# Moving a head's chain, the order of the projections and a rank buffer in a two-layer attention kernel

## The chip, the cores and the metric

One core of a Trainium2 chip runs the kernel. The metric is the time of one execution on the device, in microseconds (us). Five engines run their own instruction streams and meet through semaphores: TensorE (PE; its weight loads are shown as PEld), VectorE (DVE), ScalarE (ACT), GpSimd (POOL) and SyncE (SP), which here only issues DMA transfers. A line such as L1487 is a line of the kernel before.

## The reference

The input x is 8 batches of 1024 rows of 256 numbers. Two layers follow each other, each with a residual and a layer normalisation. The first is attention with 16 heads of width 16. Its weights are unusual: scores are exponentiated against the maximum of the *whole* row, all but a window of 64 around the diagonal are set to zero, and then a softmax runs over all 1024 columns, the zeros included:

```python
scores = jnp.einsum('bhqd,bhkd->bhqk', q, k) / math.sqrt(dh)
scores = jnp.exp(scores - jnp.max(scores, axis=-1, keepdims=True))
mask = (d <= half - 1) & (d >= -half)
scores = jnp.where(mask, scores, 0.0)
weights = jax.nn.softmax(scores, axis=-1)
out = jnp.einsum('bhqk,bhkd->bhqd', weights, v)
```

So every score is needed for the row maximum, but only the window's scores need their values. The second layer sends each row through three trees of 15 decisions, one each for queries, keys and values, to one of 16 small two-layer networks per tree, and runs ordinary attention on the results.

## The kernel before

The kernel has two parts. `window_attention` does the first layer, and sorts its result rows by the leaf that each tree picks; `leaf_attention` does the second. The change touches the first alone.

**Units and steps.** The first part works in units of one batch and one group of 8 heads: u = 2b + g, g = 0 (the even unit) and 1 (the odd one), 16 units. A unit has 64 steps: 8 heads of 8 query tiles of 128 rows. A step's own work is the row maximum of one tile. max(a, b) is computed as relu(a - b) + b: TensorE multiplies the queries with the *difference* of the two key halves (`p_diff`, L1046) and with the second key half (`p_half`, L1050), ScalarE makes relu of the first (`above`, L1170), VectorE adds the second and reduces to the maximum (L1487). Operands are kept in several bf16 parts that are stacked along the contraction: `q_stack`, `k_stack`, `d_stack`, one slot per head.

**A head's chain.** Each engine's stream is written out step by step, and everything beside the maxima hangs on a step number. A head h of a unit starts at step 8h, and its further work comes at lags from there, which run on into the next unit. Before the change: the window scores of the two halves of the rows at lags 29 and 31 (`WIN_LAGS`, `window_scores`, bank `p_win`), their exponentials at 30 and 32, the second exponential over both halves at 33, the products with the values at 35 (`weighted_values`, bank `p_pv`), the rows' totals on VectorE at 36, their transposes at 38 (`turn`) and the attention rows at 39 (`attention`). The weights lie in two buffers that heads take in turn.

**Row maxima.** For 2 heads at a time (16 steps), the maxima are transposed into a corner of `p_win` (L1035, at `MAX_AT` 18, 34, 50, 66), split into three bf16 rows (ScalarE L1174, VectorE L1499 `m_rest`, GpSimd L790 and L792) and written into `q_stack` by three DMAs that GpSimd issues (L799). The window product of an even head waits for these rows (`s_mrow`); that of each head waits for the corner to be free again (`s_mrest`, `s_go`).

**Jobs.** Other products go through one bank, `p_job`, as jobs that start at given steps (`JOBS`, `START`): two parts on TensorE in a step and the next, ScalarE and VectorE at step + 2, GpSimd at + 3. X transposes the next batch, V makes the values, S their sums, T transposes a unit's attention rows, O is the output product, R transposes normalised rows for the trees, K ranks the rows of a batch within their leaves (K0, in even units from batch 2 on). q0, q1, k0, k1 project queries and keys of the *next* unit in two halves of the rows each, and d0 makes the difference of the two key halves from a copy that k0 and k1 leave behind. For each of these five, VectorE leaves a remainder in the one buffer `rest`, and GpSimd makes the lower parts of it (L718 to L723). K0's third operation on VectorE (L1298) writes its table `row` into the same buffer `rest`, and so waits until GpSimd has done all parts.

**Loading the stacks.** When all five parts are out, SP loads the stacks of the next unit, head after head, six DMAs each (`load_stack`, L621):

```python
if h == 0:
    wait_alone(sp, s_parts, 5 * (u + 2))
    wait_alone(sp, s_twice, 5 * (u + 2))
wait_alone(sp, s_win, GH * u + h + 1)
wait_alone(sp, s_diff, STEPS * u + QT * (h + 1))
```

The first score product of a unit waits for head 0's six loads. The first projection of a unit, on ScalarE, waits until all eight stacks are loaded, as it overwrites what they are loaded from. T0 waits for the attention rows of all heads of the unit before (`s_att`).

GpSimd's stream also holds the scatters of normalised rows to their leaves (L222) and the paging of the leaves (`new_pages`).

## Time and profile before

| | us |
|---|---|
| median of 3 runs | 2134.16 |
| lowest and highest | 2130.26, 2138.42 |
| the profiled execution | 2130.9 |
| its span, first to last instruction | 2128.6 |
| TensorE, VectorE busy | 1831.8, 1603.7 |
| ScalarE, GpSimd busy | 1332.1, 895.8 |

Busy times are sums over one profiled execution. A matmul's end is modelled, so consecutive matmuls are shown longer than the distance between their starts. An idle time names what ended it. The granted clock of TensorE is a share of full speed: 1.00 is 2.4 GHz, 0.50 is 1.2 GHz.

### The profile page before, as it was taken

The page shows a single profiled execution, that of the slowest core. Times are in us where ns is not written, and L with a number is a line of the kernel's source. Part 1 is how long each engine was busy: PE and PEld are TensorE (multiplying, and loading weights), DVE is VectorE, ACT ScalarE, POOL GpSimd, SP SyncE. Part 2 cuts the span into 40 slices and gives each one's busy share as a digit, 9 for nine tenths or more (in the row PEclk, how much of TensorE's full clock was granted, in tenths as well). Part 3 has the DMA queues.
Part 4 walks back from the last instruction along what each step waited for, and adds up shares of the span by engine and source line. Part 5 has one row for each costly group of instructions (what it writes and reads, how often), then busy time and mean ns, then how long its engine had stood idle before and what let it go on. Part 6 is the DMA issues. An engine that isn't in the chain of part 4 may idle for free. (4 is left out here: it accounts for less than half of the span.)

```text
span 2128.6 us, 49363 instructions
## 1 busy us (share of the span) xinstructions
PE 1831.8 (86%) x16304; PEld 1348.5 (63%) x16304; DVE 1603.7 (75%) x4371; ACT 1332.1 (63%) x2515; POOL 895.8 (42%) x1338
## 2 busy tenths in 40 slices
PE   3989999889888998988988862878889599999997
PEld 2545556546555555565565552777778589999997
DVE  2787897877978977978978844787978377777775
ACT  2787887777777877877877713665765144434432
POOL 4323332555455455545645565000030755555511
PEclk8999999999999999999999865999999799999999
DMA  6443535346445535444354364969786323333311
GB/s 209 117 116 88 154 99 171 95 127 185 115 122 166 155 95 170 136 137 141 119 159 120 100 179 148 320 212 320 239 264 207 104 85 97 95 96 93 92 41 38
DMA packets 207316, 304.83 MB, mean 143 GB/s; under 512 B 48429, under 2 KB 108890, under 8 KB 207066
## 3 DMA queue, kind: packets, MB, share of 16 engines
q1 hardware_dynamic: 157322, 195.73, 31.4%
q0 software_dynamic: 29440, 68.98, 11.1%
q10 hardware_dynamic: 20304, 36.97, 4.7%
q8 instruction: 133, 2.18, 0.4%
q14 instruction: 117, 0.96, 0.1%
HBM read 104.16 MB, written 115.87 MB: 103 GB/s over the span
## 5 line engine op out<-in xcount | busy, mean ns | idle before, releaser
L1487 DVE CUSTOM_DVE_ANT_0 above<-p_half,above 128x512 f32<-128x512 f32 x1024 | 682.8, 680 | 161.5 <-ACT above L1170 110.7
L1170 ACT ACTIVATE above<-p_diff 128x512 f32<-128x512 f32 x1024 | 595.7, 604 | 200.9 <-PE p_diff L1046 187.7
L1046 PE MATMUL p_diff<-d_stack,q_stack 96*128 96x512 bf16 x1024 | 406.1, 399 | 51.1 <-DMA d_stack<-d_parts 43.4
L1050 PE MATMUL p_half<-k_stack,q_stack 96*128 96x512 bf16 x1024 | 403.2, 397 | 33.2 <-DVE row_max L1487 31.7
L1809 POOL DMA_INDIRECT raw<-sorted_y,slot x192 | 202.3, 1054 | 350.8 <-DMA sorted_y<-y_tile 295.7
L222 POOL DMA_INDIRECT sorted_x<-y,slot x192 | 198.8, 1035 | 90.6 <-issue 52.9
L2056 ACT ACTIVATE pt_hi<-p_one 128x512 fp32r<-128x512 f32 x128 | 69.5, 595 | 247.3 <-PE p_one L1932 247.3
L1046 PEld LDWEIGHTS p_diff<-d_stack,q_stack 96*128 96x128 bf16 x1024 | 101.4, 100 | 140.1 <-ACT above L1170 51.5
L1191 ACT ACTIVATE w_win<-p_win 128x512 f32<-128x512 f32 x256 | 154.2, 602 | 51.8 <-PE p_win L1071 48.2
L1050 PEld LDWEIGHTS p_half<-k_stack,q_stack 96*128 96x128 bf16 x1024 | 103.1, 101 | 110.2 <-DVE row_max L1487 94.0
L1844 PE MATMUL p_out<-val_hi,pt_hi 128*128 128x256 f32 x512 | 152.0, 297 | 7.1 <-DVE val_lo L2125 6.4
L1844 PE MATMUL p_out<-val_lo,pt_hi 128*128 128x256 f32 x512 | 146.6, 286 | 0.0
L1844 PE MATMUL p_out<-val_hi,pt_lo 128*128 128x256 f32 x512 | 146.5, 286 | 0.0
L1199 ACT ACTIVATE w_win<-w_win 128x1024 f32<-128x1024 f32 x128 | 137.3, 1073 | 0.1
L790 POOL CAST m_parts<-m_rest 16x128 bf16<-16x128 f32 x64 | 18.0, 281 | 279.6 <-DVE m_rest L1499 279.5
L2112 DVE TENSOR_TENSOR y_tile<-p_pair,b 128x512 f32<-128x512 f32 x141 | 97.6, 692 | 35.6 <-DMA sorted_y<-y_tile 20.9
L2154 DVE TENSOR_REDUCE top<-p_pair 128x1 f32<-128x1024 f32 x64 | 78.3, 1223 | 58.4 <-PE p_pair L1844 57.6
L799 POOL DMA_DIRECT2D q_stack<-m_parts x192 | 100.1, 529 | 38.7 <-POOL m_parts L792 38.4
L1844 PE MATMUL p_pair<-tile_t_hi,w_tile 128*64 128x256 f32 x564 | 107.5, 284 | 0.0
L1090 PEld LDWEIGHTS p_pv<-w_win,v_win 128*32 128x32 f32 x4096 | 68.9, 115 | 58.7 <-issue 52.0
L1063 PE MATMUL p_win<-outside,ident_b 128*128 128x512 bf16 x256 | 100.6, 393 | 6.2 <-ACT w_win L1191 4.5
L2094 DVE TENSOR_TENSOR tile_t_lo<-p_one,tile_t_hi 128x512 fp32r<-128x512 f32 x141 | 96.2, 683 | 12.1 <-ACT tile_t_hi L1985 11.8
(277 smaller groups left out, 4895.2 us busy)
## 6 DMA issues: line engine op xcount, KB each, us to landing
sorted_x<-zeros SPq DMA_DIRECT2D x141, 256.0 KB, 3.1
x_tile<-sorted_x SPq DMA_DIRECT2D x141, 256.0 KB, 4.2
sorted_y<-y_tile ACTq DMA_DIRECT2D x141, 256.0 KB, 3.6
q_stack<-q_parts SPq DMA_DIRECT2D x256, 96.0 KB, 2.4
k_stack<-k_parts SPq DMA_DIRECT2D x256, 96.0 KB, 2.4
d_stack<-d_parts SPq DMA_DIRECT2D x256, 48.0 KB, 2.0
v_win<-v_tiles POOLq DMA_DIRECT2D x16, 544.0 KB, 5.1
v_win<-v_tiles POOLq DMA_DIRECT2D x32, 272.0 KB, 5.9
```

What stands on the lines that cost most here:

```text
L222: pool.indirect_dma_start(self.xs[n][:, :], bass.IndirectOffsetOnAxis(ap=where, axis=0), self.y[:, b % 2, t, :], None, bounds_check=IN_ROW ...
L799: pool.dma_start(q_stack[row:row + 1, 2 * i:2 * i + 2, :], m_parts[:, part, :]).then_inc(s_mrow, 16)
L1046: nc.tensor.matmul(p_diff[s % 2][:], qs, d_stack[0:SPLIT_ROWS, h, :], start=True, stop=True).then_inc(s_diff, 1)
L1050: nc.tensor.matmul(p_half[s % 3][:], qs, k_stack[0:SPLIT_ROWS, h, HALO + S // 2:HALO + S], start=True, stop=True).then_inc(s_half, 1)
L1063: nc.tensor.matmul(p_win[:].rearrange("p (i j) -> p i j", j=WIN), ident_b[:], outside[:].unsqueeze(1).to_broadcast([P, NBLK // 2, WIN]), s ...
L1170: nc.scalar.activation(above[:, s % 4], p_diff[s % 2][:], ACT.Relu).then_inc(s_above, 1)
L1191: nc.scalar.activation(w_win[:, h % 2, NBLK // 2 * half:NBLK // 2 * half + NBLK // 2, 0:WIN], p_win[:].rearrange("p (i j) -> p i j", j=WIN ...
L1199: nc.scalar.activation(weights, weights, ACT.Exp).then_inc(s_ww, 1)
L1487: nc.vector.tensor_tensor_reduce(out=above[:, s % 4], in0=p_half[s % 3][:], in1=above[:, s % 4], scale=1.0, scalar=-3.0e38, op0=ALU.add, o ...
L1809: pool.indirect_dma_start(raw[b % 2][:, n, t, :], None, ys[n][:, :], bass.IndirectOffsetOnAxis(ap=where, axis=0), bounds_check=OUT_ROWS - ...
L1844: ins = nc.tensor.matmul(out_, l, r, start=first and n == 0, stop=last and n == 2)
L2112: nc.vector.tensor_tensor(yo[:, j % 3], p_y[j % 2].rearrange("p (t c) -> p t c", t=2), b2[n % 2][:, bass.ds(leaf * C, C)].unsqueeze(1).to_ ...
```

## The change

The chain of a head moves: window scores to lags 27 and 30, first exponentials to 28 and 31, the second exponential in two halves at 29 and 32, values to 39, totals to 40, transposes to 42, attention rows to 43. The transposes of the maxima move to steps 17, 33, 49 and 65, and from the front of TensorE's step to its end; the node scores of the trees move from 42, 58, 74, 90 to 41, 57, 73, 89. The five projections come in the order k0, k1, d0, q0, q1 (28, 32, 38, 45, 49) with T0 at 37 and T1 at 41 among them, where q0, T0, T1, q1, k0, k1, d0 stood at 28, 32, 36, 40, 44, 48, 52. K0 stays at 53. K0's table gets a buffer of its own, `leaf_rows`, and its wait for the parts goes. The job behind k1 on `p_job`, which has to wait for VectorE's second read of it, is now found by name.

```diff
--- before.py
+++ after.py
@@ -53,26 +53,26 @@
 
 
 JOBS = {
-    0: ["V0", "V1", "V2", "R3", "V3", "V4", "S0", "q0", "T0", "T1", "q1", "k0", "k1", "d0", "K0", "X0", "X1"],
-    1: ["O0", "O1", "O2", "O3", "X2", "X3", "R0", "q0", "T0", "T1", "q1", "k0", "k1", "d0", "R1", "R2"],
+    0: ["V0", "V1", "V2", "R3", "V3", "V4", "S0", "k0", "k1", "T0", "d0", "T1", "q0", "q1", "K0", "X0", "X1"],
+    1: ["O0", "O1", "O2", "O3", "X2", "X3", "R0", "k0", "k1", "T0", "d0", "T1", "q0", "q1", "R1", "R2"],
 }
 START = {
-    0: [0, 4, 8, 12, 16, 20, 24, 28, 32, 36, 40, 44, 48, 52, 53, 57, 61],
-    1: [0, 4, 8, 12, 16, 20, 24, 28, 32, 36, 40, 44, 48, 52, 53, 61],
+    0: [0, 4, 8, 12, 16, 20, 24, 28, 32, 37, 38, 41, 45, 49, 53, 57, 61],
+    1: [0, 4, 8, 12, 16, 20, 24, 28, 32, 37, 38, 41, 45, 49, 53, 61],
 }
 LAST_JOBS = {
-    (B - 1, 1): (["O0", "O1", "O2", "O3", "R0", "R1", "T0", "T1", "R2", "R3"], [0, 4, 8, 12, 24, 28, 32, 36, 40, 44]),
+    (B - 1, 1): (["O0", "O1", "O2", "O3", "R0", "R1", "R2", "T0", "T1", "R3"], [0, 4, 8, 12, 24, 28, 32, 37, 41, 45]),
     (B, 0): (["K0"], [4]),
 }
-LAST_NODES = (42, 58)
+LAST_NODES = (41, 57)
 LAST_TREE, LAST_PLACE, LAST_SCATTER, EARLY_SCATTERS = 0, 7, 25, 6
-MAX_AT = (18, 34, 50, 66)
+MAX_AT = (17, 33, 49, 65)
 PROJ = "qkd"
 
 
-WIN_LAGS = (29, 31)
-EXP_LAGS, EXP2_LAG = (30, 32), 33
-PV_LAG, TOTAL_LAG, TURN_LAG, ATT_LAG = 35, 36, 38, 39
+WIN_LAGS = (27, 30)
+EXP_LAGS, EXP2_LAGS = (28, 31), (29, 32)
+PV_LAG, TOTAL_LAG, TURN_LAG, ATT_LAG = 39, 40, 42, 43
 VALUES_AT = (24, 45)
 GROUPS, GROUP_ROWS = 4, 32
 GROUP_BLOCKS = NBLK // GROUPS
@@ -81,7 +81,7 @@
 OUTSIDE = -30000.0
 STATS_LAGS = 3, 4, 5
 SPREAD_AT, NORM_FIRST = 18, 20
-NODES_AT = (42, 58, 74, 90)
+NODES_AT = (41, 57, 73, 89)
 TREE_AT, PLACE_AT, SCATTER_AT, SCATTER_EVERY = 27, 56, 74, 4
 PLACE_STEPS = [0, 1, 2, 13, 14, 15, 17, 65, 66, 67]
 STACK_INC = 16 * 6
@@ -293,7 +293,7 @@
         level1 = sb("level1", [P, QT * NETS, 2], BF16)
         level2 = sb("level2", [P, QT * NETS, 4], BF16)
         level3 = sb("level3", [P, QT * NETS, 8], BF16)
-        row = rest[:, 0:QT * NCOL].rearrange("p (t l) -> p t l", l=LEAVES)
+        row = sb("leaf_rows", [P, QT * NETS, LEAVES])[:]
         sel = sb("sel", [P, (QT + 1) * NETS, LEAVES], BF16)
         slot_f = sb("slot_f", [P, QT * NETS])
         slot_more = sb("slot_more", [P, QT * NETS])
@@ -875,7 +875,8 @@
 
 
                     wait(pe, s_jdone, before(ALL_JOBS, b, g, j))
-                    if j and names_at(b, g)[j - 1] == "k1":
+                    banked = [name for name in names_at(b, g)[:j] if name != "d0" and present(name, b, g)]
+                    if banked[-1:] == ["k1"]:
                         wait(pe, s_kdiff, before("k", b, g, j) // 2)
                     if kind == "T":
                         pe.wait_ge(s_att, GH * u)
@@ -951,8 +952,6 @@
                             scores(u, g, 0, s_half)
                         if s + 1 < STEPS:
                             scores(u, g, s + 1, s_half)
-                    for w, i, k in maxima(b, g, s, 0):
-                        max_transpose(w, i, k)
                     for r, i, k in nodes(b, g, s, 0):
                         node_scores(r, i, k)
                     for part in (0, 1, 2):
@@ -966,6 +965,8 @@
                         turn(GH * w + hh)
                     for w, o, hh in late(b, g, s, PV_LAG):
                         weighted_values(w, o, hh)
+                    for w, i, k in maxima(b, g, s, 0):
+                        max_transpose(w, i, k)
 
             def node_scores(r, i, k):
 
@@ -1081,7 +1082,7 @@
                 k = GH * w + h
                 if h == 0:
                     pe.wait_ge(s_vwin[o], 24 * (w - o) + 48)
-                pe.wait_ge(s_ww, k + 1)
+                pe.wait_ge(s_ww, 2 * k + 2)
                 wait(pe, s_att, k)
                 for c in range(GROUP_BLOCKS):
                     for j in range(GROUPS):
@@ -1138,7 +1139,7 @@
                     at = HALO + 512 * (i % 2)
                     nc.scalar.activation(xt_hi[:, i // 2, at:at + 512], p_job[:], ACT.Copy).then_inc(s_jact, 1)
                 if kind in PROJ:
-                    if kind == "q" and i == 0:
+                    if kind == "k" and i == 0:
                         for h in range(GH):
                             wait(act, s_stack[h], STACK_INC * (u + 1))
                     parts = {"q": q_parts, "k": k_parts}[kind]
@@ -1178,8 +1179,8 @@
                     for half in (0, 1):
                         for w, o, h in late(b, g, s, EXP_LAGS[half]):
                             first_exponential(GH * w + h, h, half)
-                    for w, o, h in late(b, g, s, EXP2_LAG):
-                        second_exponential(GH * w + h, h)
+                        for w, o, h in late(b, g, s, EXP2_LAGS[half]):
+                            second_exponential(GH * w + h, h, half)
 
             def first_exponential(k, h, half):
 
@@ -1192,10 +1193,10 @@
                                      p_win[:].rearrange("p (i j) -> p i j", j=WIN), ACT.Exp,
                                      scale=DH ** -0.5).then_inc(s_e1, 1)
 
-            def second_exponential(k, h):
-
-                act.wait_ge(s_e1, 2 * k + 2)
-                weights = w_win[:, h % 2, :, 0:WIN]
+            def second_exponential(k, h, half):
+
+                act.wait_ge(s_e1, 2 * k + half + 1)
+                weights = w_win[:, h % 2, NBLK // 2 * half:NBLK // 2 * half + NBLK // 2, 0:WIN]
                 nc.scalar.activation(weights, weights, ACT.Exp).then_inc(s_ww, 1)
 
             def last_batch():
@@ -1254,7 +1255,6 @@
                     nc.vector.tensor_tensor(four(xt_lo, i), p_job[:].rearrange("p (c n) -> p c n", c=2),
                                             four(xt_hi, i).bitcast(F32), ALU.subtract).then_inc(s_jdone, 1)
                 if kind == "K":
-                    wait(dve, s_parts, before(PROJ, b, g, j))
                     rows_of_ranks(b - 2).then_inc(s_jdone, 1)
                 if kind == "X":
                     at = HALO + 512 * (i % 2)
```

## Rows read from the trace of the kernel before

**Rows 1.** The page's busy times: us (share of the span), instructions.

```profile
PE 1831.8 (86%) x16304; PEld 1348.5 (63%) x16304; DVE 1603.7 (75%) x4371; ACT 1332.1 (63%) x2515; POOL 895.8 (42%) x1338
```

**Rows 2.** Stretches: length, busy (count) of PE, PEld, DVE, ACT, POOL; PEclk, DMA, GB/s.

```profile
699.20:766.60 67.40, 62.60 (x676) 37.59 (x676) 63.41 (x208) 55.28 (x103) 37.61 (x53) 1.00 0.40 122
766.60:770.30 3.70, 0.06 (x2) 0.04 (x2) 1.14 (x6) 0.30 (x1) 0.97 (x1) 0.99 0.71 210
770.30:773.70 3.40, 3.40 (x12) 2.10 (x13) 1.40 (x4) 2.52 (x4) 0.00 (x0) 0.51 0.46 119
...
834.90:839.30 4.40, 1.40 (x16) 0.57 (x13) 2.10 (x8) 2.97 (x5) 3.58 (x6) 0.91 0.02 3
839.30:845.30 6.00, 6.00 (x47) 3.20 (x48) 6.00 (x19) 2.88 (x5) 4.04 (x13) 0.50 0.46 115
```

**Rows 3.** Waits, 60 to 1217 us: who for whom, total, times, longest.

```profile
PE p_diff L1046 <- DMA d_stack<-d_parts: 31.1, 9, 5.6
...
PE p_job L890 <- DVE att L1559: 15.2, 15, 1.5
PE p_job L900 <- DVE rest L1298: 15.1, 5, 3.0
DVE got L1295 <- issue: 11.6, 5, 2.3
...
ACT q_parts L1145 <- DMA d_stack<-d_parts: 9.4, 8, 1.6
```

**Rows 4.** Timeline of GpSimd, odd unit's end: start, length, engine, line, operation.

```profile
754.93 0.60 POOL L718 CAST k_parts<-rest 128x512 bf16<-128x512 f32 x1 [0.99 <-DVE rest L1269]
...
757.28 0.28 POOL L790 CAST m_parts<-m_rest 16x128 bf16<-16x128 f32 x1
...
758.65 1.57 POOL L799 DMA_DIRECT2D q_stack<-m_parts  x3 [0.60 <-POOL m_parts L792]
760.52 1.07 POOL L222 DMA_INDIRECT sorted_x<-y,slot  x1 [0.30 <-issue]
...
763.42 0.60 POOL L723 COPY d_parts<-d_parts 128x512 bf16<-128x512 bf16 x1
```

**Rows 5.** Timeline of SP, the same unit's end.

```profile
764.21 1.17 SPq L621 DMA_DIRECT2D q_stack<-q_parts  x2
```

**Rows 6.** Timeline of TensorE, the same unit's end.

```profile
765.12 0.38 PE L1046 MATMUL p_diff<-d_stack,q_stack 96*128 96x512 bf16 x1
765.34 0.38 PE L1050 MATMUL p_half<-k_stack,q_stack 96*128 96x512 bf16 x1
...
765.78 0.36 PE L1101 MATMUL p_pv<-ident,total 113*128 113x113 f32 x2
...
770.27 1.03 PE L1046 MATMUL p_diff<-d_stack,q_stack 96*128 96x512 bf16 x2 [3.64 <-DMA d_stack<-d_parts]
```

**Rows 7.** Timeline of VectorE at K0, even unit.

```profile
838.09 0.21 DVE L1295 COPY got<-p_job 128x48 f32<-128x48 f32 x1 [2.30 <-issue]
```

**Rows 8.** Timeline of one transpose of the maxima and what follows.

```profile
515.85 0.42 PE L1035 MATMUL p_win<-ident,row_max 128*16 128x128 f32 x1
...
516.31 0.27 ACT L1174 ACTIVATE m_parts<-p_win 16x128 bf16<-16x128 f32 x1
...
517.11 0.27 DVE L1499 SCALAR_TENSOR_TENSOR m_rest<-p_win,m_parts 16x128 f32<-16x128 f32 x1
```

**Rows 9.** Timeline of ScalarE around a second exponential.

```profile
641.83 0.59 ACT L1170 ACTIVATE above<-p_diff 128x512 f32<-128x512 f32 x1
642.31 1.06 ACT L1199 ACTIVATE w_win<-w_win 128x1024 f32<-128x1024 f32 x1
643.26 0.60 ACT L1170 ACTIVATE above<-p_diff 128x512 f32<-128x512 f32 x1
```

**Rows 10.** Timeline of TensorE's value products at the stage's end.

```profile
1226.19 0.67 PE L1090 MATMUL p_pv<-w_win,v_win 128*32 128x65 f32 x32 [1.77 <-ACT w_win L1199]
...
1230.99 1.09 PE L1090 MATMUL p_pv<-w_win,v_win 128*32 128x65 f32 x32 [1.77 <-ACT w_win L1199]
```

## The prediction

> **What bounds the kernel now.** I read the page first [rows 1]. TensorE is counted busy for 86% of the span, VectorE for 75%, ScalarE for 63%. TensorE's figure is not a measure of work: a score product is shown as 0.38 us long, yet the next starts 0.22 us after it [rows 6]. The change lies in the first stage alone, 16 units of 64 steps, about 51 to 1218 us, so I went to the stretches of two neighbouring units next [rows 2]. In the quiet part of the odd unit that ends at 770 us VectorE is busy 63.41 of 67.40 us and TensorE 62.60, at a granted clock of 1.00 (2.4 GHz). Then come two holes. From 766.6 to 770.3 TensorE works 0.06 us, and behind that hole its clock is at 0.51 (1.2 GHz) for 3.4 us, in which it is busy all the time. From 834.9 to 839.3, in the even unit, it works 1.40 of 4.40 us, and the clock stands at 0.50 for the 6.0 us after. A hole is therefore paid twice, once as a wait and once as slow products behind it.
>
> The list of waits over the stage [rows 3] says what ends them. First products of a unit wait for the loaded stack of head 0: 31.1 us in 9 waits. The transposes of x behind job K0 wait for VectorE's ranks: 15.1 us in 5. The transposes of attention (job T0) wait for the last head's rows: 15.2 us in 15. ScalarE's first query part waits for a stack still being loaded out of the buffer it overwrites: 9.4 us in 8. These four are what the change touches.
>
> **The change part by part.** All sums are made against the profiled execution: 2130.9 us, of which 2128.6 us is the span. The median of the three timed runs is 2134.16 us, 3.3 us above it.
>
> *Keys and their difference first, so that q1 ends the projections.* The stacks may be loaded when all five parts are out of GpSimd. In the odd unit GpSimd does, in order: the last key half from 754.93, the rank rows from 757.28 (two small operations and three DMA issues, to 760.22), one scatter at 760.52, the difference from 761.59 to 764.02 [rows 4]. The first load is issued at 764.21 [rows 5] and the score product starts at 770.27, 6.25 us behind the last copy, after 3.64 us idle [rows 6]. In the new order the third set of rank rows comes one step earlier (its transpose stands at step 49, not 50) and q1 is at step 49, so GpSimd has first the rank rows (2.94 us), then q1 (2.43, as the difference took). From the same starting point that is 5.4 us in place of 9.1: the loads start 3.7 us earlier. The moved pieces are SP's 48 stack loads per unit, which keep their order, and GpSimd's three operations per part; the scatters keep their steps. The wait of 3.64 us would close, but the unit also gets shorter behind that point, by the difference's pass and the key difference that VectorE no longer does there. I leave 0.5 us in each of 9 waits: 31.1 - 4.5, about **27 us** off; bounds 13 (2 us left in each) and 31. If the cover is gone in even units too, the loads start 3.7 us earlier there against 3.3 us that the unit loses (below): even.
>
> Behind each of these waits the clock was low for about 3.4 us [rows 2]. With TensorE busy all of it, up to 1.7 us is lost each time; VectorE and ScalarE share the limit, so I take 1.0 us: **9 us** off, bounds 0 and 15. Ahead of the first unit the difference's pass (2.43 us) is no longer the last piece: **2 us** off.
>
> *Ranks in a buffer of their own.* K0's third operation wrote into the buffer through which the parts go, so VectorE waited for GpSimd to finish the difference: 2.30 us before 838.09 [rows 7], as 5 times in the list of waits with 11.6 us in all [rows 3]. There are 6 such units (K0 is present from batch 2 to 7). With its own buffer it waits for nothing: 6 x 2.3 = 14, and 6 x 1.0 for the low clock behind it (6.0 us long here, up to 3.0 us each): **20 us** off, bounds 14 and 32. What is late next is K0's own three operations, some 1.2 us, ahead of x's transposes two steps later.
>
> *T0 at step 37 instead of 32, a head's rows at lag 43 instead of 39.* The last head's rows came at step 31 and T0 wanted them at step 32; now they come at step 35 and T0 at 37. One more step, close to the 1.0 us mean of the wait [rows 3]; I take two thirds: **10 us** off, bounds 5 and 15.
>
> *Windows two steps and one step earlier.* The last stack load of a unit follows the last head's second window product, now a step earlier, against ScalarE's wait of 9.4 us at the first projection. It stands in the same units as T0's, and partly causes it: **4 us** off, bounds 0 and 9.
>
> *The end of the stage.* When scores stop, heads run one behind the other: the value products stand at 1226.19 and 1230.99, each after 1.77 us idle for the second exponential [rows 10], because the next head's windows are queued behind them. With the values at lag 39 the next head's two windows (steps 35 and 38) go first. Three heads are left there, 4.8 us each; I expect about 2 us less for each, and give one back for the last: **5 us** off, bounds 0 and 8.
>
> *The second exponential in two halves.* It costs 128 more instructions on ScalarE. Back to back, the 1024-wide one takes 0.95 us from start to start (642.31 to 643.26), a 512-wide one 0.48 (641.83 to 642.31) [rows 9]: 0.01 us more per head, **1 us** for 128 if all is on the path; 0 as the lower end, for a shorter burst may even help. The Trainium skill speaks against this split: ScalarE: Activation LUTs, in What ACT_TABLE_LOAD costs, gives an instruction with immediate scale and bias 186 ns beside its elements, and back-to-back ones overlap by 93 ns, so each half more would cost 93 ns, 12 us in all, and the sum below would end at 2081 by it. The rows show a tenth of that.
>
> *Maxima at the end of step 17 instead of the front of 18, windows at lag 27.* This is what the change adds. The first window product of a head waits until the row maxima have left the bank that they share. Before, three steps lay between; now the transposes stand at the end of steps 17, 33, 49 and 65, and windows at 19, 35, 51 and 67, and what waits behind a window is all of TensorE. From the transpose to the end of the remainder on VectorE it is 1.53 us where little stands in its way (515.85 to 517.38, ScalarE's copy between) [rows 8]. In between, TensorE has a pair of score products, two small transposes and another pair: 0.44 + 0.2 to 0.36 + 0.44 [rows 6], say 1.2 us. At step 49 half of q1 lies between too, so three of four are exposed: 16 x 3 x 0.3 = **14 us** on. Bounds: 0, because the new transpose comes after work of its own step, when ScalarE and VectorE have caught up; and 64 x 1.53 = 98 us, if TensorE stands the whole chain each time.
>
> Values at lag 39 share a burst with a window and a job, but only their order changes: nothing. The head's other lags keep their distances, so does each buffer's reuse (values to rows 4 steps, exponential to values more than before).
>
> Sum: 27 + 9 + 2 + 20 + 10 + 4 + 5 = 77 off, 1 + 14 = 15 on, net 62: 2130.9 - 62 = 2069; towards the median, **2070 us**.
>
> **The rivals.** *VectorE becomes the bound.* In the quiet stretch it is at 94% [rows 2]. In a mild form, half of what the terms of T0, the windows and the low clock give back is lost (12 of 23) and the maxima's 14 us hide: 77 - 12 - 1 = 64 off, 2067, no other time than forecast. In its strong form VectorE fills the holes itself as soon as TensorE doesn't, and only its own wait at K0 (14) and half of the stacks' 27 are kept: 2130.9 - 28 = 2103. For it speaks the 94%; against it that in the even unit's hole VectorE works 2.10 of 4.40 us and has no work saved up there.
>
> *The stacks come late all the same.* If GpSimd's rank rows wait for TensorE and end 2 us later than I reckon, each of 9 boundaries keeps 2 us and its low clock: 77 - 14 - 9 = 54 off, 15 on, 2092. For it: the rank rows now stand directly ahead of the last part in the queue. Against: they start from a step that is no later than before.
>
> *The maxima hold TensorE.* The window's wait costs the whole chain of 1.53 us, four times in 16 units: 98 us against 77, 2130.9 - 77 + 1 + 98 = 2153, slower. It decides from 77 / 64 = 1.2 us each. For it: three steps became one and a bit. Against it: 1.2 us of TensorE work lies in between in any case, so the chain would have to last over 2.4 us.
>
> *It doesn't do what it says.* The ranks might wait on the bank or on pages instead; then K0's 20 us stay: 2090. Nothing in the waits speaks for it: q1's product and K0 are four steps apart, as the jobs before them.
>
> **How the numbers follow.** Forecast 0.60, late stacks 0.14 (2092), VectorE's bound 0.12 (2103), K0 unmoved 0.04 (2090), the maxima 0.06 (2153), all terms near their better ends 0.04 (2035). The forecast's own range is 2045 to 2095. VectorE's case in its strong form reaches from 2085 up to no change, and half of its chance lies within 0.5%; the maxima's lies above. With the rivals and the bounds of the maxima the range is **2035 to 2112**. A change under 0.5% (10.7 us) is one that a measurement here can hardly tell: faster 0.88 (0.60 + 0.14 + 0.04 + 0.04 + 0.06), same 0.06, slower 0.06.
>
> **What would show it.** Right: no wait of the first product for a stack over 1 us; VectorE's copy at K0 with no idle time before it; granted clock 1.00 across unit ends; T0's wait under 0.4 us in the mean; values of the last heads nearer together. Wrong: a new wait of the window product for the remainder of the maxima over 0.5 us in the mean; VectorE over 95% busy with the old waits gone and the units no shorter than 70 us.

## The result, and the profile after

The changed kernel takes 2044.47 us (median of 8 runs, 2042.52 to 2051.28), 0.9587 of the time before [0.9571, 0.9603]: faster by 89.7 us where 64 were forecast (2134.16 to 2070). Every number below that compares spans uses the two profiled executions: 2128.6 us before and 2038.1 us after, 90.5 us apart, against the prediction's net sum of 62.

The page after, busy times:

```profile
PE 1789.0 (88%) x16304; PEld 1332.5 (65%) x16304; DVE 1600.9 (79%) x4371; ACT 1341.5 (66%) x2643; POOL 899.3 (44%) x1338
```

TensorE's busy time fell by 42.8 us against [rows 1], with the same 16304 instructions. That is a first hint that its products ran faster, though not a proof: a product is shown 0.38 us long where the next can start after 0.22 [rows 6], so products that stand apart are counted longer too. The granted clock has to bear it out. Now one row for the whole first stage, from the first row maximum to the last, with the columns of [rows 2]; first before, then after:

```profile
50.77:1217.57 1166.80, 1054.07 (x10734) 639.34 (x10732) 967.12 (x3128) 905.60 (x1675) 552.55 (x867) 0.96 0.46 132
```

```profile
49.29:1129.47 1080.18, 1014.00 (x10732) 626.10 (x10730) 964.45 (x3126) 915.48 (x1802) 554.55 (x867) 1.00 0.50 142
```

The stage is 86.6 us shorter, nearly all of the gain (the start ahead of it gave 1.5 us, what follows it 2.4). TensorE's two parts add up to its length: idle 112.7 us before (1166.80 - 1054.07) and 66.2 after, 46.5 less; busy 40.1 us less. The granted clock went from 0.96 to 1.00. An average of 0.96 over 1167 us means some 47 us lost if TensorE is busy all the while, enough for the 40. So by TensorE's account a little over half of the gain is waits that went, the rest products that no longer run at 1.2 GHz. VectorE did the same work as before in less time, ScalarE the same and 127 instructions more: VectorE is now busy 964 of 1080 us.

The waits after, from 60 to 1129 us, columns of [rows 3]:

```profile
ACT w_win L1192 <- PE p_win L1072: 34.1, 52, 1.3
...
ACT k_parts L1146 <- DMA d_stack<-d_parts: 9.7, 8, 1.7
...
PE p_win L1064 <- issue: 8.4, 14, 0.7
...
PE p_win L1064 <- DVE go L1327: 3.5, 11, 0.5
...
PE p_diff L1047 <- DMA d_stack<-d_parts: 2.6, 7, 1.1
...
PE p_win L1064 <- DVE m_rest L1499: 1.8, 4, 0.6
```

Against [rows 3]: the first products' wait for their stack is 2.6 us where it was 31.1. The wait of x's transposes behind K0 (15.1) and that of T0's transposes for attention (15.2) have no row any more. ScalarE's wait for the stack under its first part, now a key part, is what it was: 9.7 us against 9.4. New are TensorE's waits ahead of a window product, 8.4 + 3.5 + 1.8 = 13.7 us ("issue" means that the profile names nothing that ended the wait).

The end of the same odd unit on GpSimd, SP and TensorE, as [rows 4 to 6]:

```profile
705.06 0.28 POOL L790 CAST m_parts<-m_rest 16x128 bf16<-16x128 f32 x1
...
706.44 1.55 POOL L799 DMA_DIRECT2D q_stack<-m_parts  x3 [0.60 <-POOL m_parts L792]
707.98 0.62 POOL L718 CAST q_parts<-rest 128x512 bf16<-128x512 f32 x1
...
709.80 0.60 POOL L723 COPY q_parts<-q_parts 128x512 bf16<-128x512 bf16 x1
```

```profile
710.59 1.18 SPq L621 DMA_DIRECT2D q_stack<-q_parts  x2
```

```profile
716.36 0.60 PE L1047 MATMUL p_diff<-d_stack,q_stack 96*128 96x512 bf16 x2 [0.21 <-DMA d_stack<-d_parts]
```

The rank rows are issued at 706.44, then q1 is cut up from 707.98 to 710.40, and SP issues the first load at 710.59. In [rows 4] a scatter and the difference stood between rank rows and load, now one part. From the first rank row's cast to the end of q1 it is 5.34 us, forecast 5.4. From that load to the first score product it is 5.77 us (6.06 before); the product waits 0.21 us, not 3.64. The same three stretches as in [rows 2], unit's end, what follows it, and K0:

```profile
713.40:717.60 4.20, 3.89 (x59) 2.53 (x58) 2.84 (x11) 4.07 (x9) 1.79 (x2) 1.00 0.75 224
717.60:721.00 3.40, 3.40 (x33) 2.51 (x31) 2.66 (x9) 2.97 (x7) 0.69 (x2) 1.00 0.50 128
774.00:778.40 4.40, 4.40 (x43) 2.50 (x41) 3.81 (x13) 3.95 (x8) 3.35 (x7) 1.00 0.54 105
```

No hole is left and the clock is 1.00 in all of them. At K0, VectorE copies straight behind the row maximum, where [rows 7] had 2.30 us of idle time:

```profile
778.28 0.68 DVE L1487 CUSTOM_DVE_ANT_0 above<-p_half,above 128x512 f32<-128x512 f32 x1
...
778.90 0.20 DVE L1295 COPY got<-p_job 128x48 f32<-128x48 f32 x1
```

The value products of the last heads, as [rows 10]:

```profile
1135.19 1.10 PE L1091 MATMUL p_pv<-w_win,v_win 128*32 128x65 f32 x32
...
1140.35 1.10 PE L1091 MATMUL p_pv<-w_win,v_win 128*32 128x65 f32 x32
```

They are 5.16 us apart, where they were 4.80: no gain here, so this step of the prediction did not come.

### The profile page after: what moved, and what is told of

Read it like the earlier page. It is cut to its first block and busy times, and to the rows that moved or that the text cites. A ratio compares the mean times of both kernels' runs of the same rounds, so it can differ in the third digit from the quotient of the medians.

```text
span 2038.1 us, 49487 instructions
## 1 busy us (share of the span) xinstructions
PE 1789.0 (88%) x16304; PEld 1332.5 (65%) x16304; DVE 1600.9 (79%) x4371; ACT 1341.5 (66%) x2643; POOL 899.3 (44%) x1338
## 5 line engine op out<-in xcount | busy, mean ns | idle before, releaser
L1171 ACT ACTIVATE above<-p_diff 128x512 f32<-128x512 f32 x1024 | 593.7, 600 | 86.6 <-PE p_diff L1047 83.8
L1047 PE MATMUL p_diff<-d_stack,q_stack 96*128 96x512 bf16 x1024 | 391.1, 385 | 30.9 <-ACT above L1171 17.1
L1051 PE MATMUL p_half<-k_stack,q_stack 96*128 96x512 bf16 x1024 | 387.1, 381 | 21.9 <-DVE row_max L1487 20.5
L1200 ACT ACTIVATE w_win<-w_win 128x512 f32<-128x512 f32 x256 | 163.3, 638 | 0.2
L1064 PE MATMUL p_win<-outside,ident_b 128*128 128x512 bf16 x256 | 98.4, 385 | 17.4 <-issue 10.3
L1844 PEld LDWEIGHTS p_out<-val_hi,pt_hi 128*128 128x128 f32 x512 | 99.5, 194 | 9.0 <-issue 9.0
L1854 PE MATMUL p_one<-ident,x_tile 128*128 128x128 f32 x564 | 87.2, 279 | 20.1 <-DMA x_tile<-sorted_x 20.1
```

What stands on the lines that cost most here:

```text
L1047: nc.tensor.matmul(p_diff[s % 2][:], qs, d_stack[0:SPLIT_ROWS, h, :], start=True, stop=True).then_inc(s_diff, 1)
L1051: nc.tensor.matmul(p_half[s % 3][:], qs, k_stack[0:SPLIT_ROWS, h, HALO + S // 2:HALO + S], start=True, stop=True).then_inc(s_half, 1)
L1064: nc.tensor.matmul(p_win[:].rearrange("p (i j) -> p i j", j=WIN), ident_b[:], outside[:].unsqueeze(1).to_broadcast([P, NBLK // 2, WIN]), s ...
L1171: nc.scalar.activation(above[:, s % 4], p_diff[s % 2][:], ACT.Relu).then_inc(s_above, 1)
L1200: nc.scalar.activation(weights, weights, ACT.Exp).then_inc(s_ww, 1)
L1844: ins = nc.tensor.matmul(out_, l, r, start=first and n == 0, stop=last and n == 2)
```

## Experiments

**Is it the buffer?** Theory: its own buffer takes the wait at K0 away. Rival: the wait goes with the order, as K0's third operation then comes behind work that is done. First the kernel before with the buffer alone:

```diff
-        row = rest[:, 0:QT * NCOL].rearrange("p (t l) -> p t l", l=LEAVES)
+        row = sb("leaf_rows", [P, QT * NETS, LEAVES])[:]
...
                 if kind == "K":
-                    wait(dve, s_parts, before(PROJ, b, g, j))
```

> The kernel before with K0's table in a buffer of its own and without its wait, and nothing else. If the terms stand by themselves, as the prediction's sum took them: 6 x 2.3 us and the low clock behind, 20 us faster, 2114. If K0's wait only covered the loading of the stacks: VectorE's 2.3 us go, but the six unit ends behind K0 now wait for head 0's stack, some 3 us each with a low clock behind it, so 15 waits of the first score product in place of 9 and a time within 5 us of before.

Measured: 2122.86 us, 0.9957 [0.9936, 0.9977], 9 us off, between the two expectations. The wait at K0 went, but these are its waits between 60 and 1217 us:

```profile
PE p_diff L1046 <- DMA d_stack<-d_parts: 37.7, 15, 5.4
...
PE p_job L890 <- DVE att L1558: 15.3, 15, 1.5
```

The stack wait rose from 31.1 us in 9 units to 37.7 in 15: in even units K0's stall had been time in which the loads could land. Then the reverse, the changed kernel with these three lines turned round:

> The changed kernel with K0's table back in the common buffer, and the wait for all parts with it. By the prediction's term: 14 to 20 us slower than the changed kernel, 2060. By the trace of the changed kernel, in which GpSimd's last subtraction for q1 ends 0.15 us after K0's first operation has started: 0.2 us in each of 6 units, 2046, no difference.

Measured: 2045.32 us, 0.9584 [0.9548, 0.962], the same as the changed kernel, and VectorE's waits at K0 are 0.8 us in all. In the new schedule the buffer is worth nothing that can be measured; the wait that I put down to it goes with the schedule.

**Is it the clock?** Theory: the slow products behind each hole cost more than the 15 us in my sum. A kernel that keeps TensorE at work during the hole, without shortening it, tells the two apart. The kernel before, with products on constants put ahead of the first score product of the units that wait:

```diff
+                        if s == 0 and u in (1, 2, 3, 4, 6, 8, 10, 12, 14):
+                            wait(pe, s_above, STEPS * u + 1 - reuse(0, 2))
+                            for _ in range(14):
+                                nc.tensor.matmul(p_diff[0][:].rearrange("p (i j) -> p i j", j=WIN), ident_b[:],
+                                                 outside[:].unsqueeze(1).to_broadcast([P, NBLK // 2, WIN]),
+                                                 start=True, stop=True)
```

> The kernel before with 14 products of constants (3.0 us at full clock) ahead of the first score product in the nine units that wait for a stack; their results are overwritten. The wait stays, the clock behind it should not fall. If TensorE alone sets the pace behind a wait, the 44 us of low clock at these places are worth about 0.42 each: 17 us faster, 2117. If VectorE and ScalarE share the limit as the prediction took it: 9 us, 2125.

Measured: 2115.95 us, 0.9933 [0.9905, 0.996]: 15.7 us off by adding work. The interval, 9 to 20 us, takes in both expectations. Next the changed kernel with head 0's loads held back, which brings the holes at the ends of units back, and then the same with the fourteen products at each of 15 units:

```diff
-                wait_alone(sp, s_diff, STEPS * u + QT * (h + 1))
+                wait_alone(sp, s_diff, STEPS * u + (63 if h == 0 and u >= 0 else QT * (h + 1)))
```

> The changed kernel with head 0's loads held until the scores of step 62 are issued. The last copy to the first product takes 6 us, and TensorE has 2.4 us of work left at that point, so 15 unit ends get a wait of 3.6 us back: 54 us. On top comes the clock behind it. If it costs what the prediction took, 1 us a wait: 2044 + 54 + 15 = 2113. If it costs what the run with products of constants suggests, 0.3 us for each us at 1.2 GHz, with 3.4 to 6.8 us each: 54 + 15 to 30, 2113 to 2128.

> The same late loads, with 14 products of constants (3.0 us) ahead of each unit's first score product. The wait stays at 3.6 us, the clock stays up: 2044 + 54 = 2098. The distance to the run without them is the clock's price alone: 15 us by the prediction's figure, up to 30 by the other; none if a low clock costs nothing here.

Measured: 2107.14 us (0.9894 [0.9853, 0.9934]) and 2089.72 us (0.981 [0.9773, 0.9847]). The wait and the stage of each, first without the added products, then with them:

```profile
PE p_diff L1047 <- DMA d_stack<-d_parts: 44.1, 15, 4.0
```

```profile
49.00:1193.44 1144.44, 1041.99 (x10732) 645.33 (x10730) 965.01 (x3122) 915.60 (x1801) 554.41 (x867) 0.97 0.47 134
```

```profile
PE p_diff L1053 <- DMA d_stack<-d_parts: 3.3, 7, 0.8
```

```profile
50.24:1179.62 1129.38, 1061.93 (x10942) 648.14 (x10940) 963.75 (x3122) 914.78 (x1801) 555.79 (x867) 1.00 0.48 136
```

The holes bring 41.5 us of waiting (44.1 - 2.6; I had put 54) and cost 62.7 us: 1.5 us for each us of hole. Of these the added products give 17.4 back. They are 210 of 0.215 us, 45 us; without them TensorE's busy time is 25 us less than in the first, and the clock is 1.00 where it was 0.97. With the 3.3 us of wait that is left they fill 48.5 us where the holes were 44.1, so they outlast the shorter holes by 4.4 us. Of 25 us of slowness 17.4 + 4.4 = 22 reach the time, about 0.9. In the kernel before, the 126 products (27 us) went with 19 us less slowness (1054.07 + 27 - 1062.23, from its rows below), outlasted the holes by 1.5 us (5.5 + 27.1 against 31.1), and gave back 15.7, again about 0.9:

```profile
PE p_diff L1052 <- DMA d_stack<-d_parts: 5.5, 5, 3.2
```

```profile
49.71:1201.96 1152.25, 1062.23 (x10860) 637.39 (x10858) 965.26 (x3125) 903.87 (x1675) 552.44 (x867) 0.98 0.46 133
```

By that share the 40 us that TensorE's work shrank by are worth some 35 us of time, an estimate, as the runs of each kernel scatter by several us: more than twice the 15 us of the sum. The price of one hole was not far off: 17.4 us for 15 holes is 1.2 us each, 15.7 for 9 is 1.7, where I had taken 1.0. The rest is low clock at places that I had not listed (the account below).

**Is the order enough, or the lags?** Theory: the order alone removes the stack waits and that is most of the gain. Rival: it needs the head's chain on its later steps. The kernel before with buffer and order alone (T0 at 32 and T1 at 36, since attention still comes at lag 39; keys' second half at 40, the difference at 43):

```diff
-    0: ["V0", "V1", "V2", "R3", "V3", "V4", "S0", "q0", "T0", "T1", "q1", "k0", "k1", "d0", "K0", "X0", "X1"],
+    0: ["V0", "V1", "V2", "R3", "V3", "V4", "S0", "k0", "T0", "T1", "k1", "d0", "q0", "q1", "K0", "X0", "X1"],
...
-    0: [0, 4, 8, 12, 16, 20, 24, 28, 32, 36, 40, 44, 48, 52, 53, 57, 61],
+    0: [0, 4, 8, 12, 16, 20, 24, 28, 32, 36, 40, 43, 45, 49, 53, 57, 61],
```

> Order and buffer of the change, the head's chain, maxima and node scores as before (T0 at 32, T1 at 36, so k0 28, k1 40, d0 43, q0 45, q1 49). If the low clock is what the prediction undervalued: waits for stacks and K0 go with 80 of the 102 us of low clock, 31 + 14 + 33 = 78 us faster, 2056, and the chain's move is worth the other 12. If the chain's move brought what the prediction missed: 27 + 9 + 2 + 20 = 58 faster, 2076, and the chain is worth 32.

Measured: 2112.77 us, 0.9901 [0.9863, 0.9938], 19 us off. Its waits:

```profile
PE p_diff L1047 <- DMA d_stack<-d_parts: 17.0, 9, 2.7
PE p_job L891 <- DVE att L1559: 16.2, 15, 1.6
PE p_job L856 <- DVE rest L1269: 15.7, 15, 1.6
```

The stage of the same kernel:

```profile
49.52:1203.39 1153.87, 1046.00 (x10734) 635.21 (x10732) 966.14 (x3125) 910.00 (x1675) 553.00 (x867) 0.97 0.46 133
```

T0's wait is whole; a query product waits for VectorE's remainder of the part before it (15.7 us), and that one for GpSimd to be done with the difference, which I had to put two steps ahead (partly of my making, as T0 and T1 hold the steps that the change frees); half of the stack wait is left, and the clock is 0.97. Then the opposite: the changed kernel with queries first again and the difference last:

```diff
-    0: ["V0", "V1", "V2", "R3", "V3", "V4", "S0", "k0", "k1", "T0", "d0", "T1", "q0", "q1", "K0", "X0", "X1"],
+    0: ["V0", "V1", "V2", "R3", "V3", "V4", "S0", "q0", "q1", "T0", "T1", "k0", "k1", "K0", "d0", "X0", "X1"],
```

> The changed kernel with its projections back in the old order (queries, then keys, the difference last); the rank buffer, windows, values, maxima and the split exponential stay as changed. If the order is what frees the ends of units, the first products of a unit wait for their stack again by about 2 us at 15 unit ends (near 30 us in the list of waits, 2.6 now), with low clock behind them at 0.3 us each: 35 to 50 us on, 2080 to 2095. If the new lags alone made the room, the stack waits stay under 10 us and the time within 10 us of 2044.

Measured: 2113.54 us, 0.9926 [0.9905, 0.9947], 69 us above the changed kernel, and more than I had put for it. Its stack wait and its stage:

```profile
PE p_diff L1047 <- DMA d_stack<-d_parts: 49.8, 15, 4.4
```

```profile
48.53:1200.89 1152.36, 1048.57 (x10732) 646.83 (x10730) 965.92 (x3122) 913.85 (x1801) 555.22 (x867) 0.97 0.47 133
```

All 15 units wait, 3.3 us each, and the clock is 0.97 again. Part of this is of my making too: the difference starts at step 54 here, two steps later than in the kernel before. So order (with the buffer) gives 19 us, everything else without it 15, both together 90: the two are not parts of a sum, as far as two runs with a handicap each can show it. With the new lags and the old order the loads are late in every unit; with the new order and the old lags holes inside the units remain; either way the clock stays at 0.97.

**Do the steps of windows, exponentials and maxima matter?** I had priced the earlier windows at 4 us off, for the last stack load alone, the values at nothing, the split at 1 us on, the maxima at 14 on. The changed kernel with windows at 29 and 31, first exponentials at 30 and 32, one second exponential at 33, maxima and nodes as before, the values still at 39:

```diff
-MAX_AT = (17, 33, 49, 65)
+MAX_AT = (18, 34, 50, 66)
...
-WIN_LAGS = (27, 30)
-EXP_LAGS, EXP2_LAGS = (28, 31), (29, 32)
+WIN_LAGS = (29, 31)
+EXP_LAGS, EXP2_LAGS = (30, 32), (33, 33)
...
-                        for w, o, h in late(b, g, s, EXP2_LAGS[half]):
-                            second_exponential(GH * w + h, h, half)
+                    for w, o, h in late(b, g, s, EXP2_LAGS[1]):
+                        second_exponential(GH * w + h, h)
```

> The changed kernel with windows, exponentials, maxima and node scores where they were before (windows at lags 29 and 31, one second exponential at 33), and values, totals and rows at the new lags, so order and T0, T1 as changed. If only the room for T0 and the projections matters: the 14 us put down to the window's wait for the maxima come back as a gain and the 4 us for the last stack load are lost, 2034 to 2048. If the earlier windows carry weight, as the run with the old chain and its 11 waits of the second window product for ScalarE (13.2 us) lets one think: 2060 or more.

Measured: 2108.81 us, 0.9907 [0.9877, 0.9937]: 64 us of the gain are gone. Its waits:

```profile
ACT w_win L1192 <- PE p_win L1072: 88.0, 96, 3.3
...
PE p_win L1064 <- ACT w_win L1192: 18.2, 19, 2.8
```

```profile
48.91:1195.61 1146.70, 1054.02 (x10704) 631.26 (x10702) 960.30 (x3124) 906.75 (x1675) 552.16 (x867) 0.99 0.47 134
```

ScalarE waits 88.0 us for window products (34.1 after), and TensorE 18.2 us for ScalarE to clear the bank ahead of a window (4.0 in the kernel before). TensorE's idle time is 26.5 us longer than in the changed kernel, its busy time 40.0, and a clock of 0.99 makes up less than half of that; products that stand apart would be the rest. Four things were moved at once here, windows, exponentials, maxima and node scores, and this run does not say which of them costs what. Next the maxima alone, back at the front of step 18:

```diff
-MAX_AT = (17, 33, 49, 65)
+MAX_AT = (18, 34, 50, 66)
...
+                    for w, i, k in maxima(b, g, s, 0):
+                        max_transpose(w, i, k)
                     for r, i, k in nodes(b, g, s, 0):
                         node_scores(r, i, k)
...
-                    for w, i, k in maxima(b, g, s, 0):
-                        max_transpose(w, i, k)
```

> The changed kernel with the transposes of row maxima back at the front of steps 18, 34, 50 and 66, one step of other work before the window instead of one and a bit. If the chain of 1.53 us from transpose to remainder is exposed as the prediction priced it (0.3 us in three of four), the wait of the window products for the remainder grows from 1.8 us by some 20 to 40 us and the kernel comes to 2060 to 2080. If TensorE's work of a step already covers the chain, it stays within 6 us of 2044.

Measured: 2116.17 us, 0.9936 [0.9916, 0.9956], 72 us above the changed kernel and beyond both expectations. Its waits ahead of window products, 77.8 us in 63, where the changed kernel has 13.7, and its stage:

```profile
ACT w_win L1192 <- PE p_win L1072: 115.6, 103, 3.6
...
PE p_win L1064 <- issue: 61.4, 50, 2.6
...
PE p_win L1064 <- DVE m_rest L1499: 16.4, 13, 2.1
```

```profile
49.97:1209.64 1159.67, 1043.55 (x10732) 639.33 (x10730) 964.63 (x3124) 917.74 (x1801) 554.09 (x867) 0.97 0.46 132
```

The clock is down to 0.97 here too, with 29.6 us more of busy time on TensorE: these holes are paid twice like the others.

One such place, first in the changed kernel, then here: transpose, ScalarE's copy, VectorE's remainder, window product.

```profile
597.25 0.27 PE L1036 MATMUL p_win<-ident,row_max 128*16 128x128 f32 x1
...
597.55 0.27 ACT L1175 ACTIVATE m_parts<-p_win 16x128 bf16<-16x128 f32 x1 [0.42 <-PE p_win L1036]
...
598.05 0.27 DVE L1499 SCALAR_TENSOR_TENSOR m_rest<-p_win,m_parts 16x128 f32<-16x128 f32 x1
...
598.42 0.38 PE L1064 MATMUL p_win<-outside,ident_b 128*128 128x512 bf16 x1
```

```profile
643.26 0.28 PE L1036 MATMUL p_win<-ident,row_max 128*16 128x128 f32 x1
...
643.51 0.59 ACT L1171 ACTIVATE above<-p_diff 128x512 f32<-128x512 f32 x1
...
643.98 0.25 ACT L1175 ACTIVATE m_parts<-p_win 16x128 bf16<-16x128 f32 x1
...
644.26 0.69 DVE L1487 CUSTOM_DVE_ANT_0 above<-p_half,above 128x512 f32<-128x512 f32 x1 [0.57 <-PE p_half L1051]
...
645.00 0.23 DVE L1499 SCALAR_TENSOR_TENSOR m_rest<-p_win,m_parts 16x128 f32<-16x128 f32 x1
...
645.33 0.38 PE L1064 MATMUL p_win<-outside,ident_b 128*128 128x512 bf16 x1 [1.17 <-issue]
```

In the changed kernel ScalarE copies 0.30 us behind the transpose, VectorE has the remainder at 598.05, and the window product at 598.42 follows with no idle time. Here the transpose is later only by one pair of score products (0.44 us by [rows 6]). But the copy then stands behind the relu of a later step (643.51) and the remainder behind a whole row maximum (644.26): from transpose to remainder 1.74 us instead of 0.80, and TensorE waits 1.17 us, until 0.1 us after the remainder's end (645.23), with every score product behind it. The turns on the other engines are written by step; a transpose one step later moves them by a step too.

Last the exponential. The changed kernel with one second exponential at lag 32:

```diff
-                        for w, o, h in late(b, g, s, EXP2_LAGS[half]):
-                            second_exponential(GH * w + h, h, half)
+                    for w, o, h in late(b, g, s, EXP2_LAGS[1]):
+                        second_exponential(GH * w + h, h)
```

> The changed kernel with one second exponential over both halves, at lag 32. By the rows of before the split costs 1 us: 2043. By the Trainium skill's fixed cost of an instruction (ScalarE: Activation LUTs, What ACT_TABLE_LOAD costs) it costs up to 12 us: 2032. If its shorter bursts are part of what the prediction missed: 2050 or more.

And the kernel before with the split alone, halves at lags 31 and 33:

```diff
-EXP_LAGS, EXP2_LAG = (30, 32), 33
+EXP_LAGS, EXP2_LAGS = (30, 32), (31, 33)
```

> The kernel before with the second exponential alone split in two halves, at lags 31 and 33 behind the first ones at 30 and 32. If the split pays by itself, because a burst of 0.95 us no longer stands ahead of the next step's subtraction, some 10 to 17 us off: 2115 to 2122. If it costs its fixed part and pays only with the new lags, 0 to 12 us on: 2132 to 2144.

Measured: 2061.9 us (0.9689 [0.9651, 0.9728]), 17 us above the changed kernel; and 2130.78 us (1.0016 [1.0002, 1.0031]), 2 us above the kernel before. The wait of score products for ScalarE's relu, whole exponential, then the changed kernel:

```profile
PE p_diff L1047 <- ACT above L1171: 22.7, 43, 1.1
```

```profile
PE p_diff L1047 <- ACT above L1171: 16.5, 35, 1.2
```

The split by itself is worth nothing. In the new schedule, where TensorE has few other waits, the burst of nearly 1 us ahead of the next relu shows, 22.7 us against 16.5, and the stage is 13.7 us longer than the changed kernel's:

```profile
49.99:1143.91 1093.92, 1016.00 (x10721) 626.28 (x10723) 962.03 (x3122) 908.10 (x1676) 554.61 (x867) 1.00 0.49 140
```

What a half costs ScalarE itself can be read in the changed kernel, from a half's start to that of the relu right behind it:

```profile
1126.88 0.63 ACT L1200 ACTIVATE w_win<-w_win 128x512 f32<-128x512 f32 x1
1127.40 1.09 ACT L1171 ACTIVATE above<-p_diff 128x512 f32<-128x512 f32 x2
```

That is 0.52 us, so two halves take 1.04 where the whole took 0.95 [rows 9]: 0.09 us a head, some 12 us of ScalarE's time for 128. My 0.48 us was the length of a relu. The Trainium skill's figures (ScalarE: Activation LUTs, What ACT_TABLE_LOAD costs) make it 93 ns for each half more, and the trace agrees. But not all of it is on the path: alone the split costs 0.4 to 6.6 us of time, and in the changed kernel it gains 17.

**Is the last stack late for the value loads?** In even units ScalarE's wait for the stack (9.7 us in 8) falls together with the loads of value windows. The first of these issued at step 29:

```diff
-VALUES_AT = (24, 45)
+VALUES_AT = (29, 45)
```

> The changed kernel with the first load of value windows issued at step 29 of an even unit instead of 24. ScalarE's first key part waits for the last head's stack in 8 units (9.7 us in all), while these loads are under way. If they are what slows the stack, the wait falls under 4 us and the kernel comes to 2030 to 2040. If the stack is late by its own start (the last window product stands at step 22, and six issues and a landing come behind it), nothing moves: 2041 to 2048.

Measured: 2042.97 us, 0.9592 [0.9573, 0.961], no different from the changed kernel's 0.9587. The wait did halve:

```profile
ACT k_parts L1146 <- DMA d_stack<-d_parts: 4.5, 5, 1.9
```

So the loads do slow the stack, as the first theory had it (it named less than 4 us), but the time it forecast from that did not come: half of the wait is worth nothing that can be measured. None of the twelve kernels beats the changed one by more than a measurement can tell.

## Why the prediction was right, and where it was not

The direction, three of the four waits and the range held; the size was under-estimated, 62 us against 90.5. The time of 2044.47 us lies just below the forecast's own range of 2045 to 2095, and nearer to the case in which all terms come near their better ends (2035, chance 0.04) than to 2070.

- *Stack waits, 27 off:* 28.5 (31.1 to 2.6). As worked out: rank rows then q1, loads 5.8 us ahead of the score product. One wait of 1.1 us is left, a little over the 1 us of the sign.
- *K0, 14 of wait:* right in size (15.1 us of x's transposes went), wrong in cause, so the size was luck. I named the buffer; in the new schedule a shared one costs nothing.
- *T0, 10 off:* 15.2, all of it. I kept a third of the wait for one step of distance; the wait is gone.
- *ScalarE's stack wait, 4 off:* missed, 9.4 to 9.7; by the last experiment half of it is worth nothing that can be measured.
- *Maxima, 14 on:* waits ahead of windows went from 4.0 us (the row below, of the kernel before) to 13.7, 10 on. The size is near, the reason was not: what decides is at which turn ScalarE and VectorE come to it. I called the transpose at the end of step 17 a cost; at the front of step 18 it would have cost 72 us. The third rival's mechanism, the chain exposed at each window, is what that kernel shows, at 1.2 us for each of 63. My sign of being wrong, over 0.5 us in the mean of such waits for the remainder, came out at its edge: 1.8 us in 4 by that name, and 8.4 in 14 with no name.

```profile
PE p_win L1063 <- ACT w_win L1191: 4.0, 7, 0.9
```

- *The clock, 9 + 6 = 15 off:* the term that was mis-sized. TensorE's busy time shrank by 40 us, worth some 35. I gave 1.0 us to each of 15 holes that I had listed, with 9 x 3.4 + 6 x 6.0 = 67 us of low clock behind them. I took the stretches of [rows 2] one by one and not the row for the stage, where the 0.96 stood to be read: 4% of 1167 us lost, so some 93 us at 1.2 GHz by this rounded share. T0's waits, for one, got no clock, and behind three of them it is low (0.50 from 514.3 to 517.7 us, 811.2 to 814.6 and 961.4 to 964.8).
- *The split, 1 on:* some 17 off in the company of the other edits, nothing by itself; on ScalarE it costs 0.09 us a head and not the 0.01 that I read. *Windows, 4 off through the stack alone:* 64 us depend on the steps of windows, exponentials, maxima and node scores together. *Values, nothing:* no run moves them alone.
- *The start, 2 off:* 1.5. *The end of the stage, 5 off:* 2.4 for all that follows it, and not for the reason given, as the heads now stand 5.16 us apart.

In waits the sum had 27 + 14 + 10 + 4 - 14 = 41 us, against 46.5 of idle time that went. With the clock at 35 in place of 15 it would have come to 82 of the 90.5. The other 8 are only accounted for, not explained: 5 are that idle time, 5 the part of TensorE's 40 us that the added products did not give back, 1 the split; start and end fall 3 short. The strong form of VectorE's rival (2103) is out, yet its reason is half true now: in the quiet part of the unit shown, from 649.9 to 713.4 us, VectorE is busy 61.41 of 63.50 us (97%), and TensorE 59.40. The sign asked for units no shorter than 70 us beside it; they take 67.5 in the mean (1080.18 / 16).

## What to carry to other kernels

Read the granted clock over the whole stage before pricing holes one by one: here a us of hole cost 1.5, and filling it with idle products gave over a quarter of that back. Where several stalls share a unit, parts tried alone prove little: the order with the buffer gave 19 us, the rest alone 15, together 90. Undone one at a time, the order cost 69 us, the place of the maxima 72, the split 17 and the buffer nothing. When an operation is moved by a step, list the turns of the other engines that move with it; half a microsecond on TensorE became 1.4 on VectorE.

## What the runs showed of the hardware

At the end of the stage, where nothing stands between them, a second exponential that reads what the first just wrote starts 0.63 us behind it (1133.13 and 1133.76 us in the changed kernel). Within the stage a relu stands between the two, and there a half of the second exponential takes 0.52 us to the next start, a relu of the same size 0.48 [rows 9]. A whole one of twice the length takes 0.95: halving it costs 0.09 us. And work added to TensorE, with the granted clock up from 0.96 to 0.98 and from 0.97 to 1.00, made two kernels faster, by 15.7 and 17.4 us.
